# Attention scores in two 640-column PSUM buffers instead of three main and two tail buffers

## The diff under test

One pair of PSUM tensors `psS[0]`, `psS[1]`, of 1,024 columns (two banks) each, takes the place of `psSm` and `psTlA`; the second tail's bank becomes `psO[1]`. A head's 512 and 128 score columns now lie side by side in one of them, so that one DVE instruction and one ACT instruction treat all 640. The second row sum and its addition go. The attention's outputs alternate between `psO[0]` and `psO[1]`. In the K and Q projections successive chunks alternate between `psS[0]` and `psS[1]`, and Q's eviction is one instruction. Debugging switches go as well, and the router's small transposes use `psS[0]`.

```diff
@@ -233,17 +235,14 @@
     OP = kb.op
     sems = {}
     ctx = contextlib.ExitStack()
-    psSm = ctx.enter_context(nc.psum_tensor("psSm", [128, 1536], F32))
-    psTlA = ctx.enter_context(nc.psum_tensor("psTlA", [128, 512], F32))
+    psS = [ctx.enter_context(nc.psum_tensor(f"psS{i}", [128, 1024], F32)) for i in range(2)]
     psPT = [ctx.enter_context(nc.psum_tensor(f"psPT{i}", [128, 1024], BF16)) for i in range(2)]
-    psO = [ctx.enter_context(nc.psum_tensor("psO0", [128, 512], F32)),
-           ctx.enter_context(nc.psum_tensor("psTlB", [128, 512], F32))]
-    tails = [psTlA, psO[1]]
+    psO = [ctx.enter_context(nc.psum_tensor(f"psO{i}", [128, 512], F32)) for i in range(2)]
     for s in SEMS:
         sems[s] = ctx.enter_context(nc.semaphore(s))
 
     def psap(t, off, dims, row0=0, nrows=128):
-        pitch = int(t.shape[1])
+        pitch = 1024 if t in psS or t in psPT else 512
         return bass.AP(t, row0 * pitch + off, [[pitch, nrows]] + dims)
 
     if dbg:
...
@@ -429,25 +429,25 @@
                 for (c0, c1, bk) in ((0, 512, 0), (512, 768, 512)):
                     for i in range(NCH):
                         pi = (i % 2) * 8 + i // 2
-                        last_mm = OP("T", lambda t, i=i, pi=pi, c0=c0, c1=c1, bk=bk, b=b: t.matmul(
-                            psap(psSm, bk, [[1, c1 - c0]]),
+                        last_mm = OP("T", lambda t, i=i, pi=pi, c0=c0, c1=c1, bk=bk, b=b, pp=pp: t.matmul(
+                            psap(psS[pp], bk, [[1, c1 - c0]]),
                             wsb[b][:, i * 128:(i + 1) * 128],
                             xfm[pi][:, c0:c1],
                             start=(i == 0), stop=(i == NCH - 1)),
-                            deps=[tok_w, x_rdy, psS_free[0]],
+                            deps=[tok_w, x_rdy, psS_free[pp]],
                             tick=(i == NCH - 1))
                 wsb_free[b] = last_mm
-                tok_ev = OP("S", lambda s, o=o, th=th: s.activation(
+                tok_ev = OP("S", lambda s, o=o, th=th, pp=pp: s.activation(
                     kT[o][:, th * 768:(th + 1) * 768],
-                    psap(psSm, 0, [[1, 768]]), ACT.Copy),
+                    psap(psS[pp], 0, [[1, 768]]), ACT.Copy),
                     deps=[last_mm], tick=True)
-                psS_free[0] = tok_ev
+                psS_free[pp] = tok_ev
                 if th == 1:
                     kT_done.append(tok_ev)
 
             qt0 = max(512, t0)
             qw = t0 + 768 - qt0
-            for o in range(NCH if "q" in pa_parts else 0):
+            for o in range(NCH):
                 b = o % 2
                 tok_w = OP("G", lambda g, o=o, b=b: g.dma_start(
                     out=bap(REG + 16384 + b * 4096, [[128, 16], [1, 128]]),
...
@@ -455,29 +455,24 @@
                     deps=[wsb_free[b]], dma="dG")
                 last_mm = None
                 rngs = ((0, 256, 0),) if qw == 256 else ((0, 512, 0), (512, 768, 512))
+                pp = o % 2
                 for (c0, c1, bk) in rngs:
                     for i in range(NCH):
                         pi = (i % 2) * 8 + i // 2
                         xc0 = qt0 - t0 + c0
-                        last_mm = OP("T", lambda t, i=i, pi=pi, c0=c0, c1=c1, bk=bk, b=b, xc0=xc0: t.matmul(
-                            psap(psTlA, 0, [[1, c1 - c0]]) if bk == 512
-                            else psap(psSm, 1024, [[1, c1 - c0]]),
+                        last_mm = OP("T", lambda t, i=i, pi=pi, c0=c0, c1=c1, bk=bk, b=b, xc0=xc0, pp=pp: t.matmul(
+                            psap(psS[pp], bk, [[1, c1 - c0]]),
                             wsb[b][:, i * 128:(i + 1) * 128],
                             xfm[pi][:, xc0:xc0 + (c1 - c0)],
                             start=(i == 0), stop=(i == NCH - 1)),
-                            deps=[tok_w, x_rdy, psS_free[1]],
+                            deps=[tok_w, x_rdy, psS_free[pp]],
                             tick=(i == NCH - 1))
                 wsb_free[b] = last_mm
                 qb_ = o % 2
-                tok_ev = OP("S", lambda s, qw=qw, qb_=qb_: s.activation(
-                    xtm[qb_][:, 0:min(qw, 512)],
-                    psap(psSm, 1024, [[1, min(qw, 512)]]),
+                tok_ev = OP("S", lambda s, qw=qw, qb_=qb_, pp=pp: s.activation(
+                    xtm[qb_][:, 0:qw], psap(psS[pp], 0, [[1, qw]]),
                     ACT.Copy, scale=SCALE), deps=[last_mm, xtm_free[qb_]], tick=True)
-                if qw == 768:
-                    tok_ev = OP("S", lambda s, qb_=qb_: s.activation(
-                        xtm[qb_][:, 512:768], psap(psTlA, 0, [[1, 256]]),
-                        ACT.Copy, scale=SCALE), deps=[last_mm, tok_ev], tick=True)
-                psS_free[1] = tok_ev
+                psS_free[pp] = tok_ev
                 tok_st = OP("Y", lambda y, o=o, qt0=qt0, qw=qw, qb_=qb_: y.dma_start(
                     out=dsl(q_dram, o * 128, o * 128 + 128, qt0 - 512, qt0 - 512 + qw, TOWN),
                     in_=xtm[qb_][:, 0:qw]), deps=[tok_ev], dma="dY")
...
@@ -569,65 +540,47 @@
                     last_pv = None
                     for hh in range(16):
                         h = 16 * half + hh
-                        sb = hh % 3
-                        tb = hh % 2
-                        tT = tails[tb]
+                        sb = hh % 2
                         kch = h // 2
                         krs = (h % 2) * 64
                         tp = (64, 0) if krs else None
-                        mm_deps = [tok_q, m_free[sb], t_free[tb], btoks[hh],
-                                   t_ones, t_mrb] + \
+                        mm_deps = [tok_q, psS_free[sb], btoks[hh], t_ones, t_mrb] + \
                             (kT_done if (half, n, qc) == (0, 0, 0) else [])
 
-                        def s_mm(t, kch=kch, krs=krs, qbi=qbi, w0=w0, sb=sb,
-                                 tT=tT, tp=tp, n=n, qc=qc):
+                        def s_mm(t, kch=kch, krs=krs, qbi=qbi, w0=w0, sb=sb, tp=tp, n=n, qc=qc):
                             lhs = bap(QB0 + qbi * 2048 + kch * 128, [[1, 128]],
                                       row0=krs, nrows=64)
-                            t.matmul(psap(psSm, sb * 512, [[1, 512]]), lhs,
+                            t.matmul(psap(psS[sb], 0, [[1, 512]]), lhs,
                                      kT[kch][krs:krs + 64, w0:w0 + 512],
                                      start=True, stop=(n == 1), tile_position=tp)
                             if n == 0:
-                                t.matmul(psap(psSm, sb * 512, [[1, 512]]),
+                                t.matmul(psap(psS[sb], 0, [[1, 512]]),
                                          onesb[0:1, :],
                                          mrowb[0:1, qc * 128:qc * 128 + 512],
                                          start=False, stop=True)
-                            return t.matmul(psap(tT, 0, [[1, 128]]), lhs,
+                            return t.matmul(psap(psS[sb], 512, [[1, 128]]), lhs,
                                             kT[kch][krs:krs + 64, w0 + 512:w0 + 640],
                                             start=True, stop=True, tile_position=tp)
                         tok_s = OP("T", s_mm, deps=mm_deps, tick=True)
                         tok_t = OP("V", lambda v, sb=sb, hh=hh: v.scalar_tensor_tensor(
-                            out=psap(psSm, sb * 512, [[1, 512]]),
-                            in0=psap(psSm, sb * 512, [[1, 512]]),
-                            scalar=-1.0, in1=bneg[hh][:, 0:512],
-                            op0=ALU.mult, op1=ALU.add), deps=[tok_s], tick=True)
-                        tok_t2 = OP("V", lambda v, tT=tT, hh=hh: v.scalar_tensor_tensor(
-                            out=psap(tT, 0, [[1, 128]]),
-                            in0=psap(tT, 0, [[1, 128]]),
-                            scalar=-1.0, in1=bneg[hh][:, 512:640],
+                            out=psap(psS[sb], 0, [[1, 640]]),
+                            in0=psap(psS[sb], 0, [[1, 640]]),
+                            scalar=-1.0, in1=bneg[hh][:, :],
                             op0=ALU.mult, op1=ALU.add), deps=[tok_s], tick=True)
                         k = hh % 8
                         tok_e = OP("S", lambda s, sb=sb, h=h, k=k: s.activation(
-                            pbuf[k][:, 0:512], psap(psSm, sb * 512, [[1, 512]]),
+                            pbuf[k][:, :], psap(psS[sb], 0, [[1, 640]]),
                             ACT.Exp, scale=-1.0,
                             accum_out=dsum[:, h:h + 1]),
                             deps=[tok_t, pb_free[k]], tick=True)
-                        tok_e2 = OP("S", lambda s, tT=tT, h=h, k=k: s.activation(
-                            pbuf[k][:, 512:640], psap(tT, 0, [[1, 128]]),
-                            ACT.Exp, scale=-1.0,
-                            accum_out=dsum2[:, h:h + 1]),
-                            deps=[tok_t2, pb_free[k]], tick=True)
-                        m_free[sb] = tok_e
```

(45 more changed lines are left out.)

## The computation

```python
q, k, v = x @ Wq, x @ Wk, x @ Wv
scores = jnp.einsum('bnqhd,bnkhd->bhnqk', qb, kc) * scale + bias
scores = jnp.where(mask, scores, -1e+30)
p = jnp.exp(scores - m)                      # m: maximum of scores and sink
out = einsum(p, vc) / (p.sum(-1) + exp(s - m))
x = layernorm(x + out @ Wo)
ffn = x @ weight.T + SCALING * (top-2 routed low-rank experts)(x)
y = layernorm(x + ffn)
```

## Baseline

| | before |
|---|---|
| time, median of 2 runs | 2463.41 us (2444.17 to 2482.66) |
| the profiled execution | 2449.49 us, span 2447.9 us |
| busy: PE, DVE, ACT | 1387.5, 705.0, 506.8 us |
| mean granted clock of the cores | 0.673 to 0.680 |
| 960 to 1300 us (attention): PE, DVE, ACT busy of 340 | 178.5, 155.9, 83.9 us; granted clock 0.50 |
| PE's waits in the Q projection, first 860 us: for ACT L477, ACT L472, DMA of wq | 8.6, 4.8, 69.2 us |
| PE's waits in the K projection, first 860 us: for the DMA of wk | 28.5 us |
| PE's longest wait before the first scores, for POOL's bias mask (L377) | 75.8 us |
| group of eight heads: first and last main addition on DVE (L598) | 1161.53 and 1170.93 us |

### Its profile

One profiled execution on the slowest core, in us unless ns is written; L12 is line 12 of the kernel. 1 busy time (PEld: TensorE's weight loads), 2 busy tenths in 40 slices (PEclk: granted clock), 3 DMA queues, 4 the chain that ended last, 5 costly groups with the idle time before them and its releaser, 6 DMA issues.

```text
span 2447.9 us, 23984 instructions; the slowest of 8 cores (2427.2 to 2447.9 us)
## 1 busy us (share of the span) xinstructions
PE 1387.5 (57%) x8194; PEld 790.2 (32%) x8242; DVE 705.0 (29%) x1604; ACT 506.8 (21%) x1398; POOL 188.2 (8%) x208
## 2 busy tenths in 40 slices
PE   4854967777931666655550366655555972259810
PEld 2433854444820233322220132222222432124400
DVE  1000220000223444444442344444442004530023
ACT  0100001111045212222226322222221122201122
POOL 2111111111011000000002100000000110001100
PEclk9997989999965555555555555555555995569955
DMA  6889777887720000000000000000002764327533
GB/s 80 81 90 101 100 104 69 84 95 97 88 33 0 9 9 9 1 9 11 13 13 0 0 9 9 9 9 9 9 1 35 76 63 138 120 35 69 52 137 120
DMA packets 279816, 122.30 MB, mean 50 GB/s; under 512 B 236946, under 2 KB 273938, under 8 KB 275602
## 3 DMA queue, kind: packets, MB, share of 16 engines
q0 software_dynamic: 237168, 74.49, 29.3%
q1 hardware_dynamic: 42530, 46.27, 6.1%
HBM read 174.26 MB, written 20.97 MB: 80 GB/s over the span
## 4 chain that ended last, share of the span: by engine, by line
PE 41%; DMA 19%; DVE 16%; issue 12%; ACT 10%; DVEq 1%; ACTq 0%; POOL 0%; SPq 0%; POOLq 0%
PE psO L666 7%; PE psPT L643 7%; DVE abf L650 5%; DMA abf<-wq 5%; DMA abf<-wk 4%; PE psSm L432 4%; DVE psSm L598 4%; PE psO L499 3%; PE psTlB L499 3%; PE psSm L586 3%; PE psSm L462 3%; DMA abf<-wv 2%; DMA af<-x 2%; DMA af<-y1scr 2%; ACT abf L609 2%
## 5 line engine op out<-in xcount | busy, mean ns | idle before, releaser
L586 PE MATMUL psSm<-abf 64*128 64x512 bf16 x256 | 140.8, 587 | 299.0 <-ACT abf L614 199.4
L609 ACT ACTIVATE abf<-psSm 128x512 bf16<-128x512 f32 x256 | 152.9, 597 | 737.8 <-DVE psSm L598 646.9
L666 PE MATMUL psO<-abf 128*64 128x128 bf16 x1280 | 182.0, 308 | 190.9 <-DVE abf L650 190.9
L643 PE MATMUL psPT<-abf 128*128 128x128 bf16 x1280 | 182.1, 308 | 113.7 <-DVE abf L637 113.7
L650 DVE COPY abf<-psPT 128x640 bf16<-128x640 bf16 x256 | 125.6, 491 | 325.9 <-PE psPT L643 325.9
L598 DVE SCALAR_TENSOR_TENSOR psSm<-psSm,af 128x512 f32<-128x512 f32 x256 | 178.9, 699 | 138.6 <-PE psTlA L594 124.9
L666 PEld LDWEIGHTS psO<-abf 128*64 128x64 bf16 x1280 | 128.0, 161 | 251.6 <-issue 251.6
L432 PE MATMUL psSm<-abf 128*128 128x256 bf16 (+1 forms) x1008 | 173.5, 331 | 47.6 <-DMA abf<-wk 28.5
L507 DVE CAST abf<-psO 128x256 bf16<-128x256 f32 x48 | 20.4, 424 | 517.3 <-PE psO L499 517.3
L643 PEld LDWEIGHTS psPT<-abf 128*128 128x128 bf16 x1280 | 115.4, 134 | 163.3 <-issue 163.3
L462 PE MATMUL psSm<-abf 128*128 128x256 bf16 (+1 forms) x504 | 106.2, 377 | 82.6 <-DMA abf<-wq 69.2
(11 more groups left out here) (137 smaller groups left out, 1596.9 us busy)
## 6 DMA issues: line engine op xcount, KB each, us to landing
abf<-wk POOLq DMA_DIRECT2D x32, 512.0 KB, 6.8
abf<-wq POOLq DMA_DIRECT2D x32, 512.0 KB, 8.1
abf<-wv POOLq DMA_DIRECT2D x16, 1024.0 KB, 9.7
abf<-qscr SPq DMA_DIRECT2D x16, 512.0 KB, 4.2
af<-x SPq DMA_DIRECT2D x8, 1024.0 KB, 7.0
abf<-wo POOLq DMA_DIRECT2D x16, 512.0 KB, 6.7
y1scr<-af SPq DMA_DIRECT2D x8, 1024.0 KB, 5.2
af<-y1scr SPq DMA_DIRECT2D x8, 1024.0 KB, 6.8
```

The lines of the kernel that those rows point to most:

```text
L586: t.matmul(psap(psSm, sb * 512, [[1, 512]]), lhs, kT[kch][krs:krs + 64, w0:w0 + 512], start=True, stop=(n == 1), tile_position=tp)
L609: tok_e = OP("S", lambda s, sb=sb, h=h, k=k: s.activation(pbuf[k][:, 0:512], psap(psSm, sb * 512, [[1, 512]]), ACT.Exp, scale=-1.0, accum_ ...
L643: tok_tp = OP("T", lambda t, k2=k2, i5=i5, ptb=ptb: t.transpose(psap(psPT[ptb], i5 * 128, [[1, 128]]), pbuf[k2][:, i5 * 128:(i5 + 1) * 128 ...
L666: ins = t.matmul(psap(psO[ob], slot * 128, [[1, 128]], row0=orow, nrows=64), vT[vch][:, h2 * 64:(h2 + 1) * 64], ptsb[ptb][:, i5 * 128:(i5 ...
```

## Timing with the edit

New time over old: 0.9967, so close to no change.

The changed kernel takes 2439.8 us (median of 43 runs, 2422.37 to 2514.04); the kernel before takes 2447.3 us (median of 42). The ratio is 0.9967, with a 95% interval of 0.9951 to 0.9983: faster by about 8 us (0.0033 x 2447), within 2%. In some executions of either kernel one die runs at a lower granted clock and takes some per cent longer, which gives the high ends of the ranges; the ratio leaves these out. The profiled execution took 2447.76 us, its cores 2406.9 to 2446.2 us.

The account below looks back on a forecast made before the run. The prediction took the attention to be bound by the two-deep hand-over of score buffers between PE, DVE and ACT, no engine being full. 2449 - 15 (attention) - 8 (projections) = 2426 us; with upward scatter 2432, 8 in 10 between 2408 and 2458.

Parts of the forecast that it names:

- Busy time in the attention is not its bound: Attention: no engine is full; PE, DVE and ACT hand score buffers round, so a two-head turn stays near 2.7 us.
- a ring: Attention: PE, DVE and ACT pass score buffers round, two deep before as after; the third main buffer buys nothing.
- The size of the merged instructions: Attention: 640 columns take about 0.84 us on DVE against 0.70 + 0.29, about 0.71 on ACT against 0.60 + 0.27.
- The gain per group: Attention, each group of eight heads: 0.35 to 0.6 us less, over 32 groups 11 to 19 us, say 15.
- The gain in the projections: K and Q projections: second score buffer takes PE off ACT's eviction; 8 of 30 us of waits counted as gain.
- The contrary case: Attention: 640 columns cost the sum of the pieces, nothing overlaps; turns grow 0.4 us, adding 38 us, giving 2470 us.

## Review

### Why the time fell in the forecast range, and which step failed

**The main cause.** The kernel became 0.33% faster (0.17 to 0.49%, about 8 us) because one addition and one exponential of 640 columns replaced pairs of 512 and 128, and with them went the second row sum and its small addition. This shortens the attention by 13 us on every core (1178.4 to 1165.3 us). With that merging undone alone, the attention took 1178.4 us again and the kernel 2454.61 us, 1.0028 (0.9990 to 1.0067) of the kernel before. About 5 us of the gain are lost again in the K and Q projections: with the projections' single score buffers put back (Q's eviction left in one instruction) the kernel stood at 0.9945 of before, with the whole change at 0.9967, which is 0.0022 x 2447 = 5 us. The two intervals overlap, so the 5 us is an estimate; that the double buffers cost time is shown by the kernel that had them alone, with the old attention: it was 0.46% slower (0.18 to 0.75%).

**Busy time in the attention is not its bound: right.** I had read a ring, PE to DVE to ACT and back to PE, two buffers deep before and after, whose turn of 2.74 us merging would hardly change. It measured 2.72 us. Per head, the additions and exponentials themselves gave DVE 0.16 and ACT 0.17 us less work (699 + 289 - 830 and 597 + 272 - 704 ns), about 40 us each over 256 heads, and ACT had one reading of the row sum less besides (205 ns, partly overlapped). Only 13 us came out at the end, since the pieces had overlapped. That the third main buffer had been of no use is shown by the kernel with the merging undone: with two main buffers it was as fast in the attention as the kernel before with three, in which every score matmul also waited for one of two tails.

**The size of the merged instructions: right.** From the two old sizes I had worked out 0.84 and 0.71 us, and 830 and 704 ns were measured. The Trainium skill, "VectorE: DVE Perf Modes", section "The TRN2 errata — SBUF-src ops pay a fixed extra latency per instruction", gives (N + 151)/0.96 ns for an fp32 `tensor_tensor` addition. Taken over to this instruction, which also multiplies by -1, that is an estimate of 824 ns for 640 columns, and the trace agrees within 1% (830 ns).

**The gain per group: right in its sum, less so in its parts.** I had forecast 0.35 to 0.6 us in each of 32 groups, for one small addition (0.27 us with its hand-over) and closer spacing of the last head (0.1 to 0.3 us). Groups with the mask row gained 0.35 us, those without 0.45: 16 x 0.35 + 16 x 0.45 = 12.8 us, against 15 in my sum. The small addition is 0.27 us of this in every group, 32 x 0.27 = 8.6 us, two thirds of the attention's gain by this reading of the timeline; no run took that addition away alone. The last head came closer by 0.11 us in the groups without the mask row only; the three turns gave 0.05 to 0.06 us.

**The gain in the projections: wrong, and this is the step that failed.** I had counted 8 of the 30 us in which PE waited for ACT's evictions there, because "the weights' transfers end nearly as late". In K they ended as late. Each chunk's transfer is issued when the matmuls with its buffer end, and lands 6.7 us later (median of the slowest core; 6.8 before); so 6.7 us of transfer, 5.3 us of matmuls and about 0.7 us of hand-over and issuing make up 12.7 of the 13 us that two chunks take, whatever the score buffers do. On the mean of eight cores PE's wait for ACT in K fell from 19.0 to 2.5 us and its wait for weights rose from 22.6 to 41.1: 41.6 us of waiting became 43.6. With the transfers taken away (two chunks' weights used for all) K fell from 110.6 to 88.0 us in its first half, which shows that they were the bound.

**A cost that I hadn't in the sum: the clock.** The waits moved together. Instead of 1 to 2 us ahead of every chunk, PE ran two chunks and then waited 2 us or more, up to 4.7 us, and during or right behind 41 of 80 such waits the granted clock fell to 0.50 (1.2 GHz instead of 2.4) for a few us; at the 86 shorter waits it never did. The half-clock time was 0.0 and 6.4 us in the two halves of K before (4.7 of it begun ahead of K's second half), and 7.2 and 17.5 us after. Work at half clock takes twice its time, so 18.3 us more of it cost an estimated 18.3/2 = 9 us, and K grew from 215.6 to 225.2 us, by 9.6. With K's single buffer put back alone, the half-clock stretches fell to 1.7 and 5.6 us, K to 216.5 us, and the kernel to 2430.0 us, 0.9928 (0.9896 to 0.9960) of before. With the transfers, and so the lumps, taken away, no half-clock stretch was left in K's first half, though PE was busy 84.43 of 85 us: the lumps do it, not denser work. The Trainium skill, "TensorE: Matmul & The Clock Gate", section "HAM oscillation — how this bites in real kernels", describes the same pattern, a wait for the next tile's DMA after which the tile starts at the low clock. The traces here agree, with lumps of 2.5 us after which 63 matmuls took 12.03 us instead of 10.60. In the page's example the waits are about 3 to 5 us and every tile starts so; here it was 41 waits of 2.05 to 4.7 us, and 39 others of 2 us or more had no fall behind them.

**Q: in part open.** Q's second half took 124.2 us before and 117.3 after, with 13 us at half clock in both, so its gain of 7 us is not the clock's; it offsets most of K's loss in that execution. To compare it with the other kernels, half of the half-clock time is taken off, as above. By this estimate it took 117.8 us before, 113.0 with one score buffer but the eviction in one instruction, and 110.6 to 112.6 in the five kernels with two buffers and that eviction. PE's wait for ACT there was 8.8, 5.9, and 0.4 to 1.3 us. So most of the gain, about 5 us, seems to be the merged eviction's, and 0 to 2 us the second buffer's. Each is one execution, and no run has the old eviction with two buffers.

**The contrary case** (640 columns over two banks cost the sum of the pieces, 38 us more) did not come: 830 ns is 158 under the sum.

**The numbers.** I had forecast 2432 us, between 2408 and 2458; 2439.8 was measured. The range also held the kernel before (2447), so that the time fell into it says little for the mechanism. The forecast gain was 23 us from one profiled run, the measured one 8, about a third: 13 of the forecast 15 in the attention, and some 5 lost where 8 were to be won.

### What to carry to other kernels

Before a second output buffer is given to a loop whose operands come by DMA, add up one input buffer's own round (issue, landing, use); if that fills the period, a wait taken away elsewhere only comes back as a wait for the DMA. Such a wait can be worse than the one it replaces: many short pauses spread over the loop kept the clock up here, the same time in lumps brought it down. Where two engines hand pieces to each other in a ring, merging saves the fixed cost at the ends of the ring and little in its turns, so price it by the chain and not by busy time. Here one addition of eight elements at the end of the chain was worth more, by the timeline, than all the DVE and ACT time saved in the turns.

### What the runs showed of the hardware that I had not expected

- Waits of nearly the same total (41.6 and 43.6 us in K) gave 6.4 and 24.7 us at the half clock, 4.7 us of each begun before K's second half. Their grouping made the difference: 41 of the changed kernel's 80 waits of 2.0 to 4.7 us came with a fall to 0.50, and none of the waits under 2 us, 86 in the changed kernel and 233 before (2 of 655 in four other kernels with the same transfers).
- With K's matmuls dense on all cores (two chunks' weights used for all), two of the eight ran K's second half at a granted clock of 0.81, neither 0.50 nor 1.00: 442 matmuls in 86 us. The same two cores, 4 and 5, had shown it from 192 us on; cores 6 and 7 showed it only in the linear layer, for 102 and 117 us from 2152 us on; cores 0 to 3 never did, and no core did in K's first half, which was as dense. The Trainium skill, "TensorE: Matmul & The Clock Gate", part 1, section "Seeing it yourself", tells of a peak-current limit at 13/16 of the clock for a whole die once three of its cores run dense matmuls. The level agrees (13/16 = 0.81); that only two cores of the die showed it at a time doesn't.
- One DVE instruction over 640 fp32 columns in two PSUM banks took 830 ns, on the line through 128 columns (289 ns) and 512 (699 ns), which gives 836: crossing a bank cost nothing.
